# Scatter by source in pairs of tiles, with each pair's sums carried into the next

## The edit

The groups become 49 groups of 4 tiles, each of two pairs. `own` holds the comparisons inside a pair, `cross` those with the pair behind it. The sum of a source is made in its last tile of the pair; where the source occurs in the next pair too, its sum is multiplied into that pair's sums by `cross`, and this row is sent to a spare row. ScalarE forms the messages and zeroes, by its scale, the sums that are not the pair's last. The additions of a pair wait for those of the last pair but one. The lines taken out are those of the kernel above.

```diff
@@ constants
-KB = 7
+KB = 4
@@ program: later = [P, 3, P], spare = [P, ET] in place of earlier = [P, KB, P], spare = [P, KB]
@@ softmax: the mask and the spare rows
+                pool.memset(later[:, :, :], 1.0).then_inc(made, 1)
+                pool.wait_ge(made, 1)
+                pool.affine_select(out=later[:, 0, :], in_=later[:, 0, :], compare_op=ALU.is_ge, fill=0.0,
+                                   base=0, pattern=[[1, P]], channel_multiplier=-1).then_inc(made, 1)
+                pool.iota(spare[:, :], pattern=[[0, ET // KB], [P, KB]], base=N, channel_multiplier=1,
@@ -602,38 +602,49 @@
                 runs.serve(pe, ident)
+def scatter_by_source(nc, a, sem, sb, bank, ident, agg0, m_dst, alpha, src_p, later, spare, ew_t, share, wrow):
     with ExitStack() as ctx:
         t_ = lambda name, shape, dt=F32: sb("b_" + name, shape, dt, ctx)
+        R, T = 3, 4
+        two, three, four = range(2), range(R), range(T)
+        key, diff = t_("key", [P, ET]), t_("diff", [P, ET])
+        keyrow = [t_(f"keyrow{b}", [P, CB], I32) for b in three]
+        own = [[t_(f"own{b}_{k}", [P, 2 - k % 2, P]) for k in range(KB)] for b in three]
+        cross = [[t_(f"cross{b}_{k}", [P, 2, P]) for k in range(KB)] for b in three]
+        cnt, nxt, last_, pick = ([t_(f"{n}{b}", [P, KB]) for b in three] for n in ("cnt", "nxt", "last", "pick"))
+        idx = [t_(f"idx{b}", [P, KB], I32) for b in three]
+        msg = [t_(f"msg{q}", [P, 2, D]) for q in four]
+        tot = [t_(f"tot{q}", [P, 2, D]) for q in four]
+        keys_in = [sem(f"b_keys_in{b}") for b in three]
+        step_s, first, msgs, summed, totals, indices = (
+            sem("b_" + s) for s in ("step", "first", "msgs", "summed", "totals", "indices"))
+        added = [sem(f"b_added{q}", pool=True) for q in two]
         HT = ET // 2
         share_r, w_r = t_("share_r", [HT, 2, P]), t_("w_r", [HT, 2, P])
         share_in, ew_turned, weights, weights_out = (sem("b_" + n) for n in ("share_in", "ew_turned", "weights", "weights_out"))
         rows2 = lambda ap: ap.rearrange("(h q p) -> q h p", h=2, p=P)
         passed = sem("passed")
+        N_STEPS = 4
+        flat = lambda ap: ap.rearrange("p o q -> p (o q)")
         with nc.Block(no_gpsimd_drain=True) as block:
             @block.sync
             def _(sp):
+                def load_keys(j, b):
+                    wait(sp, indices, j - R + 1)
                     sp.dma_start(keyrow[b][:, :], a["src_p"][ds(j * KB, KB), :].rearrange("(o k) p -> o (k p)", o=1)
                                  .broadcast_to([P, CB])).then_inc(keys_in[b], 16)
+
+                def group(j, b, i):
+                    if there(j + 2, GB):
+                        load_keys(j + 2, (b + 2) % R)
+
+                for b in two:
+                    load_keys(b, b)
+                over(sp, GB, R, 2, group)
                 sp.dma_start(share_r[:, :, :], rows2(share)).then_inc(share_in, 16)
                 sp.wait_ge(weights, 1)
                 sp.dma_start(rows2(wrow), w_r[:, :, :]).then_inc(weights_out, 16)
@@ -641,43 +652,61 @@
             @block.gpsimd
             def _(pool):
+                def scatter(j, b, n):
+                    q = (2 * b + n) % T
+                    pool.wait_ge(totals, 4 * j + 2 * n + 2)
                     pool.sem_inc(passed, 1)
+                    wait(pool, added[n], 32 * j)
                     pool.sem_inc(passed, 1)
+                    for k in two:
                         pool.indirect_dma_start(
+                            out=agg0[:, :], out_offset=bass.IndirectOffsetOnAxis(ap=idx[b % R][:, 2 * n + k:2 * n + k + 1], axis=0),
+                            in_=tot[q][:, k, :], in_offset=None, compute_op=ALU.add).then_inc(added[n], 16)
+
+                def group(j, b, i):
+                    for n in two:
+                        scatter(j, b, n)
+
+                over(pool, GB, 2 * R, 1, group)
+                for n in two:
+                    pool.wait_ge(added[n], 32 * GB)
             @block.vector
             def _(dve):
                 dve.tensor_copy(key[:, :], src_p[:, :]).then_inc(first, 1)
                 dve.wait_ge(first, 1)
+                dve.tensor_tensor(diff[:, :], key[:, :], spare[:, :], ALU.subtract).then_inc(first, 1)
+                dve.wait_ge(first, 2)
                 def group(j, b, i):
+                    step = Steps(dve, step_s, j * N_STEPS, passed)
+                    more = there(j + 1, GB)
+                    b2, i2 = (b + 1) % R, i + (b + 1) // R
+                    wait(dve, summed, 4 * (j - R + 1) + 2)
                     dve.wait_ge(keys_in[b], 16 * (i + 1))
                     for k in range(KB):
+                        lo = k % 2
+                        last = dve.scalar_tensor_tensor(flat(own[b][k][:, :, :]), keyrow[b][:, k * P:(k - lo + 2) * P],
+                                                        key[:, ds(j * KB + k, 1)], flat(later[:, 0:2 - lo, :]),
                                                         ALU.is_equal, ALU.mult, accum_out=cnt[b][:, k:k + 1])
                     step(last)
+                    dve.tensor_scalar(last_[b][:, :], cnt[b][:, :], 1.5, None, ALU.is_lt)
+                    if more:
+                        dve.wait_ge(keys_in[b2], 16 * (i2 + 1))
+                    else:
+                        dve.memset(nxt[b][:, 2:KB], 0.0)
+                    for k in range(KB if more else 2):
+                        row = keyrow[b][:, 2 * P:4 * P] if k < 2 else keyrow[b2][:, 0:2 * P]
+                        last = dve.scalar_tensor_tensor(flat(cross[b][k][:, :, :]), row, key[:, ds(j * KB + k, 1)], flat(later[:, 1:3, :]),
+                                                        ALU.is_equal, ALU.mult, accum_out=nxt[b][:, k:k + 1])
+                    step(last)
+                    step(dve.scalar_tensor_tensor(pick[b][:, :], nxt[b][:, :], 0.5, last_[b][:, :], ALU.is_lt, ALU.mult))
+                    step(dve.tensor_tensor(nxt[b][:, :], diff[:, ds(j * KB, KB)], pick[b][:, :], ALU.mult))
+                    for n in two:
+                        wait(dve, added[n], 32 * (j - R + 1))
+                    dve.tensor_tensor(idx[b][:, :], nxt[b][:, :], spare[:, ds(j * KB, KB)], ALU.add).then_inc(indices, 1)
+
+                over(dve, GB, R, 1, group)
                 dve.wait_ge(share_in, 16)
                 dve.wait_ge(ew_turned, 1)
                 dve.tensor_tensor(w_r[:, :, :].rearrange("q h p -> q (h p)"), share_r[:, :, :].rearrange("q h p -> q (h p)"),
@@ -685,24 +714,66 @@
             @block.scalar
             def _(act):
+                def messages(j, b, n):
+                    q = (2 * b + n) % T
+                    wait(act, summed, 4 * (j - 2) + 2 * n + 2)
+                    for k in two:
+                        t = j * KB + 2 * n + k
+                        ins = act.activation(msg[q][:, k, :], m_dst[:, ds(t * D, D)], ACT.Copy, scale=alpha[:, ds(t, 1)])
+                    ins.then_inc(msgs, 1)
+
+                def sums_out(j, b, n):
+                    q = (2 * b + n) % T
+                    if n == 0:
+                        act.wait_ge(indices, j + 1)
+                    wait(act, added[n], 32 * (j - 1))
+                    for k in two:
+                        act.wait_ge(summed, 4 * j + 2 * n + k + 1)
+                        act.activation(tot[q][:, k, :], bank[2 * n + k][0:P, 0:D], ACT.Copy,
+                                       scale=last_[b % R][:, 2 * n + k:2 * n + k + 1]).then_inc(totals, 1)
+
+                def group(j, b, i):
+                    for n in two:
+                        sums_out(j, b, n)
+                        if there(j + 1, GB):
+                            messages(j + 1, (b + 1) % (2 * R), n)
+
+                for n in two:
+                    messages(0, 0, n)
+                over(act, GB, 2 * R, 1, group)
             @block.tensor
             def _(pe):
+                def sums(j, b, n):
+                    q, b3 = (2 * b + n) % T, b % R
+                    o = [bank[2 * n + k][0:P, 0:D] for k in two]
+                    before = there(2 * j + n - 1, 2 * GB)
+                    if n == 0:
+                        pe.wait_ge(indices, j + 1)
+                    pe.wait_ge(msgs, 2 * j + n + 1)
+                    wait(pe, totals, 4 * (j - 1) + 2 * n + 2)
+                    own_, m = own[b3], msg[q]
+                    p0 = pe.matmul(o[0], own_[2 * n][:, 0, :], m[:, 0, :], start=True, stop=not before)
+                    pe.matmul(o[1], own_[2 * n][:, 1, :], m[:, 0, :], start=True, stop=False)
+                    p1 = pe.matmul(o[1], own_[2 * n + 1][:, 0, :], m[:, 1, :], start=False, stop=not before)
+                    if before:
+                        qb, c = (q - 1) % T, (cross[b3][0:2] if n else cross[(b - 1) % R][2:4])
+                        for k in two:
+                            pe.wait_ge(totals, 4 * j + 2 * n - 1 + k)
```

(67 more changed lines are left out.)

## The program it belongs to

```python
def _L0_gnn_ref(x, edge_index, a_i, a_j, W):          # x: 50000 x 128
    idx_j, idx_i = edge_index[0], edge_index[1]       # 25000 sources, 25000 destinations
    ...
    alpha = e_exp / denom[idx_i]
    m = x + x @ W
    out = jax.ops.segment_sum(alpha[:, None] * m[idx_i], idx_j, num_segments=n)
    return jax.nn.gelu(out, approximate=False)
```

## The kernel as it stood

| what | us |
|---|---|
| median of the runs | 3059.01 |
| the profiled execution's own time | 3057.93 |
| its span in the profile | 3056.2 |
| first issue of an addition (L652) after the span's start | 562.5 |
| last issue of an addition | 1005.6 |
| GpSimd busy in 562.5 to 1007.2 | 316.13 of 444.70 |
| TensorE, VectorE, ScalarE busy there | 227.24, 174.65, 26.42 |
| granted TensorE clock there, share of full speed | 0.72 |

### Profiler output for the unedited kernel

How to read it: one execution, slowest core, us unless ns; L and a number is a source line. 1 busy time by engine, 2 the same in 40 slices (tenths; PEclk the granted TensorE clock), 3 DMA queues, 4 the chain that set the end, 5 groups by cost and what they waited for, 6 DMA issues and landing times. The chain is left out here.

```text
span 3056.2 us, 46596 instructions
## 1 busy us (share of the span) xinstructions
PE 2039.8 (67%) x10847; PEld 1580.6 (52%) x10847; DVE 1832.6 (60%) x7040; ACT 1653.3 (54%) x3590; POOL 1849.8 (61%) x1834
## 2 busy tenths in 40 slices
PE   4776765555554244444469999939999995666656
PEld 2444443555454133333358888827777774444444
DVE  4444445544433366666559888957767665656554
ACT  3444444000000377777759888938888884344433
POOL 6777774477677677777610000047777764777777
PEclk9999999876776565656579999979999997888888
DMA  5555553344343688888655544435656553222221
GB/s 178 192 178 189 189 179 110 61 60 58 51 59 45 206 276 268 281 283 272 210 179 181 177 171 169 148 114 170 194 184 194 183 168 104 63 71 71 75 73 55
DMA packets 221905, 465.35 MB, mean 152 GB/s; under 512 B 43753, under 2 KB 99734, under 8 KB 221808
## 3 DMA queue, kind: packets, MB, share of 16 engines
q1 hardware_dynamic: 143408, 354.88, 33.9%
q0 software_dynamic: 78400, 109.47, 17.0%
HBM read 276.14 MB, written 195.89 MB: 154 GB/s over the span
## 5 line engine op out<-in xcount | busy, mean ns | idle before, releaser
L1395 POOL DMA_INDIRECT m_xg<-table,m_from_i x392 | 370.1, 944 | 151.1 <-issue 109.1
L435 POOL DMA_INDIRECT a_xg<-in_x,a_cur x392 | 371.4, 947 | 127.2 <-issue 106.4
L652 POOL DMA_INDIRECT agg<-b_tot,b_idx x196 | 316.1, 1613 | 167.7 <-DMA agg<-b_tot,b_idx 68.9
L702 PE MATMUL bank<-b_msg,b_same 128*128 128x128 f32 x1568 | 238.3, 328 | 200.9 <-DVEq L674 200.9
L702 PEld LDWEIGHTS bank<-b_msg,b_same 128*128 128x128 f32 x1568 | 233.2, 242 | 205.9 <-DVEq L674 116.0
L504 ACT ACTIVATE a_hs<-a_xg,a_ln_nmr,a_ln_y 128x128 f32<-128x128 f32 x392 | 156.0, 480 | 240.6 <-DVE a_ln_nmr L101 230.5
L1114 POOL COPY d_z<-d_ag 128x8 f32<-128x8 f32 x49 | 9.9, 202 | 436.6 <-DMA table<-d_z 417.1
L818 POOL DMA_INDIRECT agg<-e_res,e_to_i x196 | 202.6, 1033 | 73.1 <-issue 56.5
L1639 POOL DMA_INDIRECT n_xg<-table,n_from_i x196 | 187.6, 957 | 97.5 <-issue 56.7
L691 ACT ACTIVATE b_tot<-bank 128x512 f32<-128x512 f32 x28 | 16.7, 597 | 421.3 <-DMA agg<-b_tot,b_idx 265.3
L982 PE MATMUL bank<-ident,e_h 128*128 128x128 f32 x196 | 54.6, 435 | 278.7 <-ACT e_h L931 278.7
(11 more groups left out here) (298 smaller groups left out, 6343.1 us busy)
## 6 DMA issues: line engine op xcount, KB each, us to landing
agg<-a_zeros SPq DMA_DIRECT2D x49, 528.0 KB
d_ag<-agg SPq DMA_DIRECT2D x49, 528.0 KB, 5.4
table<-d_z SPq DMA_DIRECT2D x49, 528.0 KB, 3.0
m_nx<-table SPq DMA_DIRECT2D x49, 528.0 KB, 5.7
agg<-a_zeros SPq DMA_DIRECT2D x49, 512.0 KB
e_na<-agg SPq DMA_DIRECT2D x49, 512.0 KB
x<-e_na SPq DMA_DIRECT2D x49, 512.0 KB, 6.3
d_x<-x SPq DMA_DIRECT2D x49, 512.0 KB, 4.5
```

The source lines that it names most:

```text
L435: pool.indirect_dma_start(out=xg[b][:, k, :], out_offset=None, in_=a["x"][:, :], in_offset=bass.IndirectOffsetOnAxis(ap=cur[b][:, k:k + 1] ...
L652: pool.indirect_dma_start(out=agg0[:, :], out_offset=bass.IndirectOffsetOnAxis(ap=idx[b][:, k:k + 1], axis=0), in_=tot[b][:, k, :], in_off ...
L702: last = pe.matmul(bank[2 * b + o // K][0:P, o % K * D:(o % K + 1) * D], same[b][k][:, o, :], msg[b][:, k, :], start=(k == o), stop=(k == ...
L1395: pool.indirect_dma_start(out=xg[b][:, k, :], out_offset=None, in_=x2[0:N, :], in_offset=bass.IndirectOffsetOnAxis(ap=from_i[b][:, k:k + 1 ...
```

## On the chip

Run time went down by 2.9%.

The median is 2970.23 us (2968.25 to 2971.45, 4 runs) against 3058.53 us before: a ratio of 0.9713, with an interval of 0.9701 to 0.9725, or 88 us less.

A forecast was written before the change was run, and what follows sets the result against it. The prediction took GpSimd, alternating between issuing seven additions and waiting for them to land, as the stage's bound. Saving 60 us there and 10 us before the first addition, 70 us in sum, gave 2990 us, range 2970 to 3022 us.

The forecast's parts named there:

- The landing, some 1.7 us after an issue's end, is hidden behind two issues: GpSimd's waits between pairs: two further issues with their gaps, 3.9 us, outlast the 1.7 us landing, so issuing never breaks.
- the 60 us that were forecast for the stage: GpSimd's stage from the first addition: 384 us in place of 444.6 us, 60 us less than before.
- From the first issue on the stage takes 384 us: GpSimd's additions issued without a break: 316.1 us of issuing plus 195 gaps of 0.35 us make 384 us.
- the term 195 x 0.35 us = 68 us for the gaps: Gaps between GpSimd's issues: 195 of them at 0.35 us each, added to 316.1 us of issuing.
- The other engines make a pair in the 3.9 us that GpSimd needs, and the carry stays hidden: Engines feeding GpSimd: TensorE 2.2 us a pair, ScalarE 1.9 us, VectorE about 5 of 7.8 us for two pairs.
- The prediction's way to a slower kernel: Carry between pairs: products, copies, messages and hand-overs in series, 5.0 us a pair, about 3095 us; slower had chance 0.07.
- 0.9 us for hand-overs: Hand-overs between engines in the serial carry chain: about 0.9 us of the 5.0 us a pair.
- The first addition comes 10 us earlier: Start of GpSimd's additions: the first needs one pair and 3 products instead of 28, an estimated 10 us earlier.

## Afterwards

### Why the prediction was right, and where its sum was off

The main cause of the gain: an addition is no longer waited for by the next one. Before, GpSimd stood still after every group of seven until the last transfer had landed, 27 times 2.55 us; after, two further issues with their gaps, 2 x (1.55 + 0.30) = 3.7 us, fill that time, and 1.2 us of such waits are left in the whole stage. The wait alone, put into the old groups of seven with rows that can't collide, took the kernel from 3056.69 to 2994.06 us and the stage from 443.1 to 376.6 us, first to last issue, 66.5 of the 86.5 us of span that the whole change saves; some 61 of these are the waits themselves. Taken out of the changed kernel, so that a pair waits for the last pair, it made the kernel 3191.54 us, with 97 such waits of 2.53 us.

Step by step:

- *The landing, some 1.7 us after an issue's end, is hidden behind two issues.* Right: the gaps at the bounds of pairs are 0.30 us like the others, and an adding transfer still lands 3.3 us after its issue began. The 27 waits, down from 2.55 to 0.30 us, are 61 us, which is the 60 us that were forecast for the stage. What had to be hidden was more than the 1.7 us that the forecast compared with, as a wait lasted 2.55 us from the issue's end, 0.8 us beyond the landing; two issues with their gaps cover that too. The Trainium skill, "Perfetto Trace Analysis", section "DMA Instruction — SWDGE (GPSIMD)", says that the profiler ends such an instruction when its descriptors are written and not when the data has moved; the trace agrees, with an issue of 1.55 us and a landing at 3.3 us.
- *From the first issue on the stage takes 384 us.* Too long by 16 us; it took 368.4 us. The step that failed is the term 195 x 0.35 us = 68 us for the gaps, with the 316.1 us carried over for the issues. The 0.35 us were a mean over 168 gaps that held four long ones, of 2.0 to 3.2 us, in a row of gaps of 0.30 us; none of the four came back, and the gaps took 59.9 us. That is 8 us. The issues took 308.4 in place of 316.1 us, another 8 us. That ScalarE now forms the messages isn't the reason: with the messages back on VectorE an issue took 1.573 us, as against 1.574 us. The traces point at VectorE's comparisons of sources, which take up to 1.15 us (896 columns) in groups of seven and 0.48 us (256 columns) in pairs. How they bear on the issues is shown below the list.
- *The other engines make a pair in the 3.9 us that GpSimd needs, and the carry stays hidden.* Right: after the first pair GpSimd waited 1.8 us in all for the copies. With plain writes in place of additions, whose issue takes 0.985 us, the same chain of products, copies and messages kept a pace of 2.7 us a pair. The engines' work was sized well enough: TensorE was busy for 2.3 us a pair (forecast 2.2), ScalarE for 1.2 us (1.9) and VectorE for 3.6 us in two pairs (5). The prediction's way to a slower kernel, 5.0 us a pair one behind the other, did not come about; its 0.9 us for hand-overs came from no row.
- *The first addition comes 10 us earlier.* Right: 10.2 us. It goes with the size of the batch: the four kernels with pairs start their additions at 550.6 to 552.3 us, the two with groups of seven at 560.8 and 562.5 us.

Most of the lengthening of issues falls on those that began while a comparison, begun at least 0.1 us earlier, was still running, and it is about as long as that comparison ran on, less 0.1 us. Two rows from before the change:

```profile
693.47 1.15 DVE L670 SCALAR_TENSOR_TENSOR b_same<-b_keyrow,b_key,earlier 128x896 f32<-128x896 int32 x1
...
694.16 1.87 POOL L652 DMA_INDIRECT agg<-b_tot,b_idx  x1 [0.30 <-issue]
```

The comparison ran on for 0.46 us, and the issue took 0.33 us more than the usual 1.545 us. Before, 40 issues met such a comparison, at 0.32 us more each on average, 13 us in all; after, 44 did, at 0.09 us, 4 us in all. The 109 issues before and 86 after that no comparison ran beside took at most 0.02 us more than usual. This is read from the timelines; no run changed the width of the comparisons alone.

In sum 60 + 10 us were forecast and 76 + 10 us measured: 2990 us against 2970.23 us. That is 0.23 us inside the range of 2970 to 3022 us, and two of the four runs lie below it (2968.25 and 2969.69 us): that the range held is luck, while the mechanism and the size of its main term were right.

### What to carry to other kernels

Here a wait for a transfer that the same queue had just issued cost about 2.5 us every time (2.55 us 27 times before, 2.53 us 97 times in the pairs that waited for the last pair). One more batch between an issue and the wait for it hid that, as the batch took 3.7 us to issue. With plain writes, where two issues and their gaps take 2.5 us, 27 gaps ended with a landing again, at 0.5 us each in place of 0.30 us. The rest of the change is what it needs to be allowed, here a carry that keeps batches under way from meeting in a row. Each batch under way has its own counter here; no run tried a common one. Smaller batches without the longer wait made things worse, 3191.54 us with pairs against 3056.69 us with groups of seven, since they pay for the landing more often.

A forecast is better made from the usual gap and the rare long ones apart, 0.30 us and four times 2 to 3 us, than from their mean. And a total that agrees with a theory says little until the stage itself is looked at: with the messages back on VectorE the kernel took 2977.38 us, as the theory of longer issues asked, but the issues were no longer than before, and the 7 us lay behind the stage.

### What the runs showed of the hardware

An indirect transfer of 128 rows that adds takes GpSimd 1.55 us to issue, and the same transfer as a plain write 0.96 us (medians of 196). A wait that is already met adds nothing to the 0.30 us between two issues. A wait for the transfer just issued ends some 2.5 us after the end of its issue, while the transfer lands some 1.7 us after it; no row names what fills the 0.8 us between. The four gaps of 2.0 to 3.2 us inside groups before were absent after and in the old groups of seven with the new wait, and one of 2.2 us came with the plain writes; no row names what ended them. Issues met by a running comparison on VectorE were lengthened in all six traces, by 0.09 to 0.32 us on average, and multiplications put on VectorE beside them did not lengthen them on average (1.573 against 1.574 us).

Two pairs of additions under way landed no later than one group by itself had: 3.3 us at the median in both. TensorE's granted clock was 0.72 of full speed on average in the stage before, 0.79 after and 0.93 with plain writes (185.5 us of matmuls in 268 us). These are means over stretches at its two levels: before, 1.00 from 564 to 577 us (2.4 GHz) and 0.50 from 578 to 587 us (1.2 GHz). GpSimd set the pace of the stage before, with its issues and its waits for landings, and after, with its issues; with plain writes 25 us of waits for copies and landings came on top.
